# Routing by taking maxima in turn, with running counts from shifted bf16 products, in a four-layer decoder kernel

**Profiler page.** One profiled execution on the slowest core, in us unless ns is written; L12 is line 12 of the kernel. 1 busy time (PEld: TensorE's weight loads), 2 busy tenths in 40 slices (PEclk: granted clock), 3 DMA queues, 4 the chain that ended last, 5 costly groups with the idle time before them and its releaser, 6 DMA issues. The chain is left out here.

```text
span 2770.7 us, 31859 instructions
## 1 busy us (share of the span) xinstructions
PE 2361.6 (85%) x11410; PEld 1572.0 (57%) x11410; DVE 1306.6 (47%) x2786; ACT 890.4 (32%) x1996; POOL 664.1 (24%) x751
## 2 busy tenths in 40 slices
PE   6898978879688759996899989999988647999995
PEld 3454654546447647775444555444556524888873
DVE  5766256662646631112667445567444551333325
ACT  3444235452243222221456323465322110111110
POOL 3034231212202112221100122100121035332346
PEclk9989989999789779998999999999999668999997
DMA  9000000000000322221000000000000032666633
GB/s 361 2 1 1 0 1 1 1 1 1 8 0 22 134 94 99 97 96 64 1 16 1 1 1 0 1 1 1 1 1 1 0 122 97 217 222 232 224 129 117
DMA packets 59109, 164.13 MB, mean 59 GB/s; under 512 B 6529, under 2 KB 41089, under 8 KB 50913
## 3 DMA queue, kind: packets, MB, share of 16 engines
q0 software_dynamic: 20032, 90.00, 9.3%
q1 hardware_dynamic: 38960, 72.59, 7.5%
HBM read 119.84 MB, written 42.73 MB: 59 GB/s over the span
## 5 line engine op out<-in xcount | busy, mean ns | idle before, releaser
L646 ACT ACTIVATE arena<-PS,arena 128x512 f32<-128x512 f32 (+3 forms) x512 | 305.7, 605 | 202.6 <-DVE arena L689 172.2
L689 DVE TENSOR_REDUCE arena<-PS 128x1 f32<-128x512 f32 (+3 forms) x512 | 273.0, 583 | 136.0 <-PE PS L591 84.9
L585 PE MATMUL PS<-arena 64*128 64x512 f32 (+3 forms) x1024 | 292.7, 564 | 31.8 <-ACT arena L646 21.3
L297 POOL TENSOR_TENSOR arena<-arena 128x4 f32<-128x4 f32 x41 | 47.0, 1145 | 754.7 <-DVE arena L308 440.8
L2312 PE MATMUL PS<-arena 128*128 128x256 f32 (+2 forms) x1128 | 215.9, 348 | 0.9 <-DVE arena L2357 0.9
L2312 PEld LDWEIGHTS PS<-arena 128*128 128x128 f32 (+1 forms) x1128 | 182.3, 183 | 28.9 <-issue 1.3
L585 PEld LDWEIGHTS PS<-arena 64*128 64x128 f32 x1024 | 103.6, 186 | 144.0 <-ACT arena L646 95.6
L615 PE MATMUL PS<-arena 128*128 128x128 f32 x1280 | 170.7, 278 | 15.7 <-ACT arena L646 12.8
L870 POOL TENSOR_TENSOR arena<-arena 128x512 f32<-128x512 f32 (+2 forms) x108 | 88.8, 825 | 381.8 <-ACT arena L841 376.2
L615 PEld LDWEIGHTS PS<-arena 128*128 128x128 f32 x1280 | 137.4, 141 | 69.4 <-ACT arena L646 48.0
L982 PE MATMUL PS<-arena 128*128 128x512 f32 x384 | 168.0, 594 | 3.1 <-ACT arena L999 3.1
(11 more groups left out here) (395 smaller groups left out, 3932.4 us busy)
## 6 DMA issues: line engine op xcount, KB each, us to landing
arena<-e SPq DMA_DIRECT2D x8, 2048.0 KB, 8.6
slots<-zeros SPq DMA_DIRECT2D x1, 10112.0 KB, 60.8
arena<-slots SPq DMA_DIRECT2D x32, 256.0 KB, 3.3
yslots<-arena POOLq DMA_DIRECT2D x32, 256.0 KB, 2.6
arena<-w3a SPq DMA_DIRECT2D x1, 4106.0 KB, 13.6
yslots<-zeros SPq DMA_DIRECT2D x1, 4096.0 KB, 32.9
arena<-w3b SPq DMA_DIRECT2D x1, 3593.0 KB, 20.2
arena<-yslots SPq DMA_DIRECT2D x6, 512.0 KB, 5.8
```

The source lines that it names most:

```text
L585: ins = nc.tensor.matmul(PS[:, hh, 0:w], q[:, t * P:(t + 1) * P], k[:, 0:w], start=True, stop=not cfg["causal"])
L646: nc.scalar.activation(PRB[m % 6][:, 0:w], PS[:, hh, 0:w], ACT.Exp, bias=nmax[:, m:m + 1], accum_out=rsum[:, col:col + 1]).then_inc(s["pro ...
L689: nc.vector.tensor_reduce(nmax[:, m:m + 1], PS[:, hh, 0:w], AX, ALU.max, negate=True).then_inc(s["nmax"], 1)
```

**Timings so far.**

- median of 3 runs: 2774.49 us (2771.5 to 2775.27)
- the profiled execution's own time: 2772.54 us
- its span (first to last instruction): 2770.7 us
- PE busy: 2361.6 us (85%)
- DVE busy: 1306.6 us (47%)
- ACT busy: 890.4 us (32%)
- POOL busy: 664.1 us (24%)
- mean granted clock of PE: 0.927

**Task.**

```python
# layer 2: 8 experts, the best 2 of a token, at most 640 places for an expert
logits = xt @ w_g
top_v, top_i = jax.lax.top_k(logits, 2)
exp_mask = one_hot(top_i, 8)                       # (k, token, expert)
exp_rank = cumsum(exp_mask.reshape(2 * T, 8), 0) - 1
exp_mask = exp_mask * (exp_rank < 640)
...
# layer 3: 16 experts in 4 groups; the best 2 groups, then the best 4 experts
sfc = sigmoid(x @ gate_w.T) + gate_bias
group_scores = top_k(sfc.reshape(T, 4, 4), 2).sum(-1)
tmp = where(in_one_of_the_best_two_groups, sfc, 0.0)
_, topk_idx = jax.lax.top_k(tmp, 4)
topk_w = scores[topk_idx] / (scores[topk_idx].sum() + 1e-20)
```

**Patch.** Both routings find the chosen experts by taking the largest value in turn (`dve_take`): the maximum of a token's values, the experts that equal it, the lowest number among those, its one-hot, and then that expert's value is lowered out of reach. That is six steps on one value for each expert of each token (five in the last round of layer 2). The masks are written in bf16. The counts come from PE alone (`pe_positions`): the triangle times all masks, and then the square of ones times the masks shifted by one segment, by two, and so on, all added up in PSUM; 32 products of 256, 248, ... 8 columns in layer 2, 16 of 256, 240, ... 16 in layer 3, where another 16 of 16 columns give each expert's count. The weighting by tile number goes from DVE to POOL (`pool_onehots`, two products of 640 elements), it counts tiles from 1 to 16 for both choices, and a third column group in `highs` tells second choices; so `dve_rows` needs no division. An unused slot now reads row 0 of a tile of zeros, which SP writes at the start of the program, and the tokens are kept in one transfer behind it instead of two.

```diff
+        def dve_take(ch, val, picks, tops, e, signal=None):
+            v = nc.vector
+            m = val.shape[1]
+            key = etile[:, 0:m * e].rearrange("p (t i) -> p t i", i=e)
+            least = etile[:, m * e:m * e + m]
+            place = counting[:, 0:e].unsqueeze(1).to_broadcast([P, m, e])
+            def over(z):
+                return z.unsqueeze(2).to_broadcast([P, m, e])
+            for k, (pick, top) in enumerate(zip(picks, tops)):
+                ch.link(v.tensor_reduce(top, val, AX, ALU.max))
+                ch.link(v.tensor_tensor(key, val, over(top), ALU.is_equal))
+                ch.link(v.scalar_tensor_tensor(out=key, in0=place, scalar=-float(P), in1=key, op0=ALU.add, op1=ALU.mult))
+                ch.link(v.tensor_reduce(least, key, AX, ALU.min))
+                ins = v.tensor_tensor(pick, key, over(least), ALU.is_equal)
+                if signal is not None and k == len(picks) - 1:
+                    ins.then_inc(signal, 1)
+                    return
+                ch.link(ins)
+                ch.link(v.scalar_tensor_tensor(out=val, in0=pick, scalar=NEG, in1=val, op0=ALU.mult, op1=ALU.add))
...
         def dve_onehots(ch, lows, highs, low, high, n, nh, signal):
             V = nc.vector
-            ch.link(V.tensor_tensor(highs[:, :, 1, :], high.unsqueeze(2).to_broadcast([P, n, nh]),
+            ch.link(V.tensor_tensor(highs[:, :, 2, :], high.unsqueeze(2).to_broadcast([P, n, nh]),
                                     counting[:, 0:nh].unsqueeze(1).to_broadcast([P, n, nh]), ALU.is_equal))
-            ch.link(V.tensor_tensor(highs[:, :, 0, :], highs[:, :, 1, :],
-                                    counting[:, 1:n + 1].unsqueeze(2).to_broadcast([P, n, nh]), ALU.mult))
-            V.tensor_scalar(highs[:, :, 1, :], highs[:, :, 1, :], lane_f, None, ALU.mult)
+            V.tensor_scalar(highs[:, :, 1, :], highs[:, :, 2, :], lane_f, None, ALU.mult).then_inc(signal, 1)
             V.tensor_tensor(lows, low.unsqueeze(2).to_broadcast([P, n, P]),
                             counting.unsqueeze(1).to_broadcast([P, n, P]), ALU.is_equal).then_inc(signal, 1)
...
+        def pool_onehots(highs, n, nh, signal):
+            for k in range(n // NT):
+                ins = nc.gpsimd.tensor_tensor(highs[:, k * NT:(k + 1) * NT, 0, :], highs[:, k * NT:(k + 1) * NT, 2, :],
+                                              counting[:, 1:NT + 1].unsqueeze(2).to_broadcast([P, NT, nh]), ALU.mult)
+            ins.then_inc(signal, 1)
+        def pe_positions(to, chosen, n, e):
+            for d in range(n):
+                ins = nc.tensor.matmul(to[:, d * e:n * e], ones16[:, :] if d else upto16[:, :], chosen[:, 0:(n - d) * e],
+                                       start=d == 0, stop=d == n - 1)
             return ins
+        def pe_rows(pe, to, lows, highs, n, nh):
+            order = list(range(NT, n)) + list(range(NT))
+            for i in order:
+                w = 3 if i >= NT else 2
+                ins = nc.tensor.matmul(to[:, 0:w * nh], lows[:, i, :], highs[:, i, 0:w].rearrange("p w h -> p (w h)"),
+                                       start=i == NT, stop=i == NT - 1)
+            return ins
         def dve_rows(ch, psum, nh, whole, from_row, to_row, temp, signal):
             V = nc.vector
...
+            ch.link(V.tensor_copy(rows, psum[:, nh:2 * nh]))
+            V.scalar_tensor_tensor(out=from_row, in0=psum[:, 0:nh], scalar=float(P), in1=rows, op0=ALU.mult, op1=ALU.add
+                                   ).then_inc(signal, 1)
+            ch.link(V.scalar_tensor_tensor(out=rows, in0=psum[:, 0:nh], scalar=float(P), in1=rows, op0=ALU.mult, op1=ALU.add))
+            ch.link(V.tensor_scalar(hole, rows, 0.0, None, ALU.is_equal))
+            V.tensor_tensor(hole, hole, away, ALU.mult)
+            ch.link(V.scalar_tensor_tensor(out=rows, in0=psum[:, 2 * nh:3 * nh], scalar=float(B * T), in1=rows,
+                                           op0=ALU.mult, op1=ALU.add))
+            V.scalar_tensor_tensor(out=to_row, in0=hole, scalar=-float(P), in1=rows, op0=ALU.add, op1=ALU.add
+                                   ).then_inc(signal, 1)
...
         def dve_route2(v, base):
...
-            dve_rank(ch, val, rank, E2)
...
+            masks = temp(NT * E2).bitcast(BF16)
             mk = masks.rearrange("p (k t e) -> p k t e", k=2, e=E2)
...
+            dve_take(ch, val, [mk[:, k] for k in range(2)], [top2[:, k] for k in range(2)], E2, s["tables"])
             diff, ed, pk = temp(NT), temp(NT), temp(2 * NT).rearrange("p (k t) -> p k t", k=2)
             V.tensor_tensor(diff, top2[:, 1], top2[:, 0], ALU.subtract).then_inc(s["diff"], 1)
+            dve_context3_scaled(v)
             nseg = 2 * NT
...
+            pos = temp(nseg * E2)
             v.wait_ge(s["table_psum"], 1)
...
+            ch.link(V.tensor_tensor(pos, PS[:, 2, 2 * P:4 * P], masks, ALU.mult))
             dve_context3_features(v)
...
         def dve_route3(v, base):
...
-            dve_rank(ch, sfc, rank, E3)
...
+            top = temp(NT)
+            dve_take(ch, sfc, [onehot[:, k] for k in range(TOPK3)], TOPK3 * [top], E3)
+            V.tensor_scalar(chosen3.rearrange("p (t e) -> p t e", e=E3), sfc, NEG / 2, None, ALU.is_lt).then_inc(s["chosen"], 1)
...
             v.wait_ge(s["rank_psum"], 1)
...
+            pos, count = temp(NT * E3), temp(E3)
+            ch.link(V.tensor_copy(count, PS[:, 1, 0:E3]))
+            ch.link(V.tensor_copy(pos, PS[:, 0, 0:NT * E3]))
...
             pool_norm(pool, N_CTX)
-            pool.wait_ge(s["kept"], 32)
+            pool.wait_ge(s["tables"], 2)
+            pool_onehots(high2, 2 * NT, HI2, s["tables"])
+            pool.wait_ge(s["kept"], 16)
+            pool.wait_ge(ld["zeroed"], 48)
             pool.wait_ge(s["slots"], 1)
...
+            sp.dma_start(slots2[0:P, :], zeros[:, :]).then_inc(ld["zeroed"], 16)
...
+            g.tensor_copy(ones16[:, :], ones)
+            g.tensor_copy(upto16[:, :], region("upto"))
...
-            pe.wait_ge(s2m["tables"], 2)
+            pe.wait_ge(s2m["tables"], 4)
```

More of the change, by code:

```diff
@@ L1721, in program @@
         lg3 = region("PT", 0, NT * E3)
-        chosen3 = temps[:, 4096 - NT * E3:]
+        chosen3 = temps[:, 4096 - NT * E3:].bitcast(BF16)[:, 0:NT * E3]
         def dve_floor(ch, out_, of, unit, more=0):
@@ L1751, in dve_rows @@
             V = nc.vector
-            rows, hole, past, away = temp(nh), temp(nh), temp(nh), temp(nh)
+            rows, hole, away = temp(nh), temp(nh), temp(nh)
             V.tensor_scalar(away, hole_u[:, 0:nh], float(whole + P), None, ALU.add)
[L1754 to L1762, removed]
+            ch.link(V.tensor_copy(rows, psum[:, nh:2 * nh]))
[8 more added lines that the diff above has]
+                                   ).then_inc(signal, 1)
         def dve_route2(v, base):
@@ L1815, in dve_route2 @@
                 V.memset(first[:, e:e + 1], float(e * CAP - 1))
-            ch.link(V.tensor_tensor(pos, pos, masks, ALU.mult))
             place, slot, picked = temp(nseg), temp(nseg), temp(nseg * E2)
@@ L1834, in dve_route2 @@
             v.wait_ge(s["table_psum"], 2)
-            dve_rows(ch, PS[:, 1, 2 * P:2 * P + 2 * HI2], HI2, 2 * NT * P, from_row2[:, :], to_row2[:, :], temp, s["slots"])
+            dve_rows(ch, PS[:, 1, 2 * P:2 * P + 3 * HI2], HI2, 2 * NT * P, from_row2[:, :], to_row2[:, :], temp, s["slots"])
             for name, n in (("copied", 1), ("o_psum", 1)):
@@ L2175, in rows @@
                     at_ = bass.IndirectOffsetOnAxis(ap=from_row2[:, n:n + 1], axis=0)
-                    nc.gpsimd.indirect_dma_start(out=xs[g][:, t, :], out_offset=None, in_=slots2[0:B * T, :], in_offset=at_
+                    nc.gpsimd.indirect_dma_start(out=xs[g][:, t, :], out_offset=None, in_=slots2[0:(NT + 1) * P, :], in_offset=at_
                                                  ).then_inc(s[f"x{g}"], 16)
@@ L3137, in _ @@
             pe.wait_ge(s2m["tables"], 1)
-            masks = temps[:, 2 * NT * E2:4 * NT * E2]
-            nc.tensor.matmul(PS[:, 2, 2 * P:4 * P], region("upto"), masks, start=True, stop=True)
-            nc.tensor.matmul(PS[:, 3, 2 * P:4 * P], ones, masks, start=True, stop=True
-                             ).then_inc(s2m["table_psum"], 1)
+            masks = temps[:, NT * E2:2 * NT * E2].bitcast(BF16)
+            pe_positions(PS[:, 2, 2 * P:4 * P], masks, 2 * NT, E2).then_inc(s2m["table_psum"], 1)
             pe_context3(pe)
-            pe.wait_ge(s2m["tables"], 2)
+            pe.wait_ge(s2m["tables"], 4)
             pe.wait_ge(s3k["kv_ready"], 2 * kv3["heads"])
-            pe_rows(pe, PS[:, 1, 2 * P:2 * P + 2 * HI2], low2, high2, 2 * NT).then_inc(s2m["table_psum"], 1)
+            pe_rows(pe, PS[:, 1, 2 * P:2 * P + 3 * HI2], low2, high2, 2 * NT, HI2).then_inc(s2m["table_psum"], 1)
             pe.wait_ge(done, STAGE["route2"])
@@ L3153, in _ @@
             pe.wait_ge(s3m["chosen"], 1)
```

(6 more changed lines are left out.)

63 lines of the change are left out of this document (7 added, 56 removed).

**After the run.** The edit saved 0.71% of the run time.

| | before | after |
|---|---|---|
| median of 4 runs each, side by side | 2772.99 us (2771.26 to 2775.27) | 2753.72 us (2750.0 to 2756.74) |
| ratio | | 0.9929, 95% interval 0.9912 to 0.9947 |
| the profiled execution, own time and span | 2772.54, 2770.7 us | 2751.99, 2750.2 us |
| DVE busy | 1306.6 us | 1282.5 us |
| POOL busy | 664.1 us | 671.0 us |

The time fell by 19.3 us, 0.7%; 2754 was forecast. The change was timed again in the second set of experiments: 0.9929, 0.9916 to 0.9941.

The account below looks back on a forecast made before the run. Each routing was taken as a serial stretch between PE stretches, with DVE the busy engine. Layer 3's 15.1 us plus layer 2's 4.4 us made 19.5 us off, forecast 2754 us, range 2747 to 2760.

Parts of the forecast that it names:

- Rival (b): Narrow products on PE in both routings pay a fixed price, 67 ns to 0.27 us each: 2756.5 to 2763 us; chance 0.12.
- The first, third and fourth steps: Layer 2: ranking and masks replaced, PE 3.0 us earlier; L1801 to L1818 goes, 4.2 us; L1736 leaves DVE, 1.53 us.
- The second: Layer 2's counts: 32 PE products take 3.8 us, transposes keep 1.06 us, so L2502 starts 1.0 us earlier.
- rival (a): Layer 2: POOL is not held up, or PE's clock rises within the counts: 2751 us, or down to 2748; chance 0.2.
- The fifth step: Layer 2: POOL's two products, 1.5 us each, end 3.0 us behind L1739; PE's row table starts 3.6 us earlier.
- The seventh: Layer 2's `dve_rows`: 2.27 us becomes some 1.5 us, `to_row` 3.9 us ahead; 4.4 us taken for the gather.
- two readings: Layer 2's first gather: still begins 0.36 us after `to_row`, 3.9 us gained, or follows `from_row`, 4.8 us gained.
- The rows' arrival: Layer 2: gathered rows were let take as long to arrive as before, keeping the 4.4 us.
- the signs named ahead: Profile marks: L1767's first product ending 1.5 us after L1761, L1783 at 983.4, gather at 987.7, routing 3 19 to 20 us earlier.
- Rival (c): Behind each routing PE's clock stays lower for longer: no gain from 20 us of such work, 50 us gives 2779; chance 0.03.
- the layer 2 term: Layer 2's routing chain: PE reaches the gathered rows 4.4 us earlier.
- Rival (d): Layer 2: the gather stays tied to SP's weight transfer, so layer 2 gives nothing: 2759 us; chance 0.06.

Follow-up runs that it names:

- the second set of experiments: One chip: the change itself, 2754.65 us; only layer 3's new routing, 2756.12; only layer 2's, 2767.53; the change with PSUM comparison and later weight loads, 2741.89.

**Why the prediction was right, point by point.**

**Layer 3.** Forecast 15.1 us, measured 15.1 (from the first step of the old ranking or of `dve_take` to the last step: 47.23 us before, 32.09 after). The 24 steps take 0.42 us and follow at 0.46. The counts are hidden, with 1.26 us to spare where 0.6 was said, because PE took 2.42 us and not 3.1: a product of 16 columns costs 27.5 ns (0.44 us from L3157's start to L1774's, 16 of them), not 67. Rival (b), a fixed price of 67 to 270 ns, is refuted.

**Layer 2.** Forecast 4.4 us, measured 5.7 (from routing 2's start to PE on the rows, 44.30 us and 38.63). Step by step, net of the 0.28 us:

| place | forecast ahead | measured |
|---|---|---|
| PE's counts start | 3.0 | 2.99 |
| L2503 (before L2502) | 1.0 | 1.90 |
| the place of each choice, L1834 (L1818) | 5.2 | 6.12 |
| the big comparison, L1761 (L1739) | 6.7 | 7.64 |
| PE's row table, L1783 (L1745) | 3.6 | 5.30 |
| `to_row` | 3.9 | 5.65 |
| first gather | 4.4 | 5.96 |
| PE on the rows | 4.4 | 5.67 |

The first, third and fourth steps are right in their own size. The second was mis-sized by 0.9 us: from the first count to the first transpose PE took 3.38 us and not 3.8, and the transposes took 0.64 and not 1.06. The transposes gained by PE's clock, which rose within the counts; the counts gained in part by it and in part because narrow products cost less than 67 ns, as layer 3 shows at the lower level. The rise is one of rival (a)'s two conditions; the other, POOL not held up, did not come. The fifth step had the mechanism right, and was mis-sized by 0.8 us: where DVE does not hold them up the products take 1.26 us each (2.49 for two), not 1.5, and here they stand out by 2.34 us, not 3.1. The seventh was right in size and wrong in working. From L1791 to the gather it gave 1.17 us (4.79 ahead at L1791, 5.96 at the gather), where 1.3 was chosen between two readings. The fill before `to_row` shows that the gather goes by `from_row`, and for that reading 1.7 had been said: it counted the 0.9 us by which `from_row` now leads `to_row` as new, though before it led by 0.55 already (991.70 - 991.15). The rows' arrival, taken as unchanged, took 0.29 us longer. Of the signs named ahead, L1767's first product ended 1.11 us behind L1761 (1.5 was said), L1774 took 3.52 us (not over 5), L1783 started at 981.43 (983.4), the first gather at 985.82 (987.7), and routing 3 ended 18.83 us earlier (19 to 20).

**Behind the routings.** The prediction named a later stage that differs by more than 2 us as a sign against it. There is one: 2.9 us in layer 3's attention, from PE's clock, which no term had. It took back nearly half of what layer 2 gave by the end of its experts (6.24 us net of the start). Rival (c) had PE's clock as a loss right behind each routing. There it was a small gain: from its start on the gathered rows PE was at 0.50 for 5.81 us, before for 6.96, which is the 0.57 us that the experts of layer 2 gained. Behind routing 3, from PE's start on the scattered rows, it was 5.02 us and 7.04 before, which is 1.0 of the 1.68 us gained between routing 3's end and the span's end; for the rest no cause was sought. The loss came 100 us behind the first step on the results of layer 2's experts. One sum of rival (c) does not follow: 50 us of work at twice its time would add 50 us to 2754, and 2779 is what 25 us give. The spans' 20.51 us are so 0.28 (the start) + 5.67 + 0.57 - 2.89 + 0.06 + 15.14 + 1.68; the medians differ by 19.3. That the medians came within 0.3 us of the forecast is in part luck: the layer 2 term, too small by 1.3 us, and the gains behind the routings stood against the loss by the clock, which no term had.

**Rival (d)**, a gather tied to SP's transfer, is refuted as worded, since the gather moved with its list. But the transfer does set how soon the rows land: 12.95 us beside it, 5.76 without.

**What to carry to other kernels.**

A serial routing between PE stretches is priced well by counting steps and links on its engine, so long as the stages behind it keep their length; take that length from several profiled executions, since here it moved by 3 us with no edit in it. When a product is moved from a busy engine to an idle one, look for what the two share: here 1.5 us taken off DVE came back as 2.3 us on POOL, until one input of DVE's big comparison was put in PSUM. And look at what else starts at the moment that the shortened chain ends: the largest gain beyond the change itself, 7 us, lay in two loads that nobody waited for yet.

**What the hardware showed that I had not expected.**

- DVE and POOL hold each other up in either order. POOL's first product waited for L1761 to end, and then L1848 took 1.25 us and L1849 1.18 us, where the kernel with the comparison from PSUM has 0.18 and 0.24 for the same two: they end with POOL's products. The prediction had only seen POOL wait. The Trainium skill says in "SBUF — State Buffer", section "Who interferes with whom", that whoever comes second blocks until the first is finished. The trace agrees with that in both orders. The same section says that a DVE instruction with at most one SBUF input, outside the two-port modes, does not contend, and the 2.49 us beside the comparison from PSUM agree with that too. L1849, a TENSOR_SCALAR with one tensor input and one number for each partition, was held up all the same.
- The timeline's releaser is the last semaphore event before the start. The gather was put down to `to_row` and starts 0.9 us after `from_row` whatever `to_row` does (0.91 to 0.94 us in all thirteen traces).
- PE's granted clock rose from 0.50 to 1.00 while PE worked on the 32 bf16 products, which stand where two f32 products left it at 0.50, and so the transposes behind them took 0.64 us instead of 1.06.
